# Layer 0's output chain by three groups instead of two waves, and two smaller moves of work in a gated two-layer kernel

**Profiler page.** How to read it: one execution, slowest core, us unless ns; L and a number is a source line. 1 busy time by engine, 2 the same in 40 slices (tenths; PEclk the granted TensorE clock), 3 DMA queues, 4 the chain that set the end, 5 groups by cost and what they waited for, 6 DMA issues and landing times.

```text
span 230.9 us, 5020 instructions
## 1 busy us (share of the span) xinstructions
PE 212.4 (92%) x1835; PEld 162.3 (70%) x1835; DVE 137.6 (60%) x457; ACT 111.4 (48%) x257; POOL 47.3 (20%) x76
## 2 busy tenths in 40 slices
PE   0797999999998899999999999989999998999895
PEld 0673667576677668777685996656656776899894
DVE  5688766566887788577565233647735355555311
ACT  4588385453544643247724664444344545003362
POOL 1702000023303231017640004731300112040000
PEclk9999999999999999999999999999999999999999
DMA  6999940000000232003875321100000000020011
GB/s 196 290 362 424 380 138 3 0 3 0 3 0 4 18 24 16 0 1 119 276 220 172 106 69 46 49 26 0 0 4 3 0 0 3 1 91 3 13 37 45
DMA packets 25791, 18.16 MB, mean 79 GB/s; under 512 B 11566, under 2 KB 22942, under 8 KB 25511
## 3 DMA queue, kind: packets, MB, share of 16 engines
q1 hardware_dynamic: 25255, 16.79, 24.1%
q0 software_dynamic: 512, 1.05, 1.4%
HBM read 14.24 MB, written 3.28 MB: 76 GB/s over the span
## 4 chain that ended last, share of the span: by engine, by line
PE 81%; DVE 9%; ACT 3%; DMA 3%; issue 2%; SPq 1%; POOL 0%; ACTq 0%; DVEq 0%
PE ps_s L310 19%; PE ps_a L310 17%; PE ps_o L427 10%; PE ps_t L303 8%; PE ps_t L310 8%; PE ps_o L534 7%; PE ps_o L310 4%; PE ps_t L747 3%; DMA const<-in_const 3%; PE ps_o L571 2%; DVE mx L1288 2%; PE ps_s L316 2%; DVE st L1209 1%; DVE lin L1274 1%; ACT q L938 1%
## 5 line engine op out<-in xcount | busy, mean ns | idle before, releaser
L1025 ACT ACTIVATE p<-ps_s 103x768 f32<-103x768 f32 x32 | 25.9, 811 | 33.0 <-PE ps_s L310 33.0
L1288 DVE TENSOR_REDUCE mx<-ps_a 128x8 f32<-128x616 f32 x30 | 23.9, 797 | 17.8 <-PE ps_a L310 17.5
L427 PE MATMUL ps_o<-p,vm 103*36 103x128 f32 x384 | 27.1, 277 | 0.0
L427 PEld LDWEIGHTS ps_o<-p,vm 103*36 103x36 f32 x384 | 18.9, 112 | 8.6 <-issue 7.4
L534 PEld LDWEIGHTS ps_o<-moe,p 128*128 128x128 f32 x160 | 19.4, 192 | 3.8 <-issue 3.3
L534 PE MATMUL ps_o<-moe,p 128*128 128x128 f32 x160 | 20.0, 276 | 0.0
L1188 ACT ACTIVATE q<-ps_o,mb 128x128 f32<-128x128 f32 x32 | 9.1, 368 | 21.5 <-PE ps_o L310 14.9
L854 POOL TENSOR_SCALAR nin<-mv 128x2 f32<-128x2 f32 (+2 forms) x15 | 3.2, 214 | 66.6 <-DVE mv L1212 59.9
L855 POOL TENSOR_TENSOR rstd<-nin,neghalf 128x4 f32<-128x4 f32 (+3 forms) x18 | 15.9, 881 | 1.5
L938 ACT ACTIVATE linT<-ps_t 128x128 f32<-128x128 f32 (+2 forms) x26 | 9.8, 379 | 12.5 <-PE ps_t L303 12.5
L310 PE MATMUL ps_s<-q,kblk 64*103 64x128 f32 x192 | 14.4, 282 | 0.5 <-ACT p L1025 0.5
(11 more groups left out here) (218 smaller groups left out, 422.2 us busy)
## 6 DMA issues: line engine op xcount, KB each, us to landing
tw<-in_tw SPq DMA_DIRECT2D x2, 2048.0 KB, 12.3
mw<-in_moe SPq DMA_DIRECT2D x13, 256.0 KB, 3.2
moe<-in_moe SPq DMA_DIRECT2D x2, 1024.0 KB, 9.3
slots_in<-mw SPq DMA_DIRECT2D x1, 832.0 KB, 16.5
x<-in_x SPq DMA_DIRECT2D x1, 512.0 KB, 6.0
base<-in_base SPq DMA_DIRECT2D x2, 256.0 KB, 5.4
slots_out<-mw SPq DMA_DIRECT2D x1, 512.0 KB, 18.0
slots_out<-p SPq DMA_DIRECT2D x8, 64.0 KB, 2.1
```

Source lines behind the costliest of these rows:

```text
L427: ins = pe.matmul(o[64 * r:64 * r + VW, a * TOK:(a + 1) * TOK], vm[layer][:, b, c, a, r, :], p32[0:CH, n % PRING, r, c * TOK:(c + 1) * TOK ...
L1025: act.activation(p32[0:CH, n % PRING, :, :], bank(key)[0:CH, :, 0:NC * TOK], ACT.Exp).then_inc(bank_free(key), 1)
L1288: dve.tensor_reduce(mx[:, b % 3, a, :].rearrange("t (r c) -> t r c", r=SIDES)[:, :, 32:32 + HG], bank(key)[:, :, 0:KEYS].rearrange("t r (h ...
```

**Starting point.**

| | before |
|---|---|
| median of 3 runs | 231.87 us (231.79 to 232.79) |
| the profiled execution | 232.75 us, span 230.9 us |
| PE busy | 212.4 us (92%) |
| DVE busy | 137.6 us (60%) |
| ACT busy | 111.4 us (48%) |
| POOL busy | 47.3 us (20%) |
| chain that ended last | PE 81%, DVE 9%, ACT 3%, DMA 3%, issue 2% |

**Computes.**

```python
x = x + tanh(g_xattn[0]) * L0_xattn(layernorm(x), ctx)   # 16 heads, rms norm + 8 bit quantisation ahead of the output product
x = x + tanh(g_ffn[0])   * L0_ffn(layernorm(x))          # 8 experts, top 2 by a router, silu
x = x + tanh(g_xattn[1]) * L1_xattn(layernorm(x), ctx)   # 16 heads, biases
x = x + tanh(g_ffn[1])   * L1_ffn(layernorm(x))          # weights mixed per batch from mean gates, gelu
```

**Patch.** There are three moves. In layer 0 the output chain goes by groups `POSTS` of 2, 2 and 4 batches, and the first two start at fixed steps of the attention loop. Beside the first experts, the second wave's operations are put elsewhere in the orders of the four engines. Of layer 1, the gate's turn and product for the second group go behind the attention loop, where products without a use stood; and GpSimd takes the root for the first wave's queries ahead of the seventh scatter instead of behind the eighth.

```diff
+POSTS = [(0, 2), (2, 2), (4, 4)]
+SCALED_AT, SQUARES_AT, QUANT_AT, POST_TURN = [6, 10], [7, 11], [8, 12], [12, 13]
...
 # TensorE, in layer 0's loop (POST_STEP is 9)
-                    if layer == 0 and i == POST_STEP + 6:
-                        pe.wait_ge(sem("w0q"), 3)
-                        for half in range(2):
-                            post0_half(half)
...
-                if i == POST_STEP + 5:
-                    turn_post0(0)
+                if i in POST_TURN and i > POST_TURN[0]:
+                    post0(POST_TURN.index(i) - 1)
+                if i in POST_TURN:
+                    turn_post0(POST_TURN.index(i))
+                if i == POST_TURN[1] + 1:
+                    post0(1)
                 if i == POST_STEP + 7:
+                    turn_experts_half(0)
                     values_by_key(0)
                 if i == POST_STEP + 8:
-                    turn_experts_half(0)
+                    turn_experts_half(1)
                     values_by_key(1)
-                if i == POST_STEP + 9:
-                    turn_experts_half(1)
-                    idle_products(1)
...
 # TensorE, the experts
             for n in range(EXPERTS):
-                expert_out(n, beside_expert)
-                if n == 1:
-                    post0(1)
+                expert_out(n)
+                if n == 1:
+                    turn_post0(2)
+                if n == 3:
+                    turn_experts(1)
                 if n + AHEAD < EXPERTS:
                     hidden(n + AHEAD)
-                if n == 2:
-                    turn_experts(1)
+                if n == 1:
+                    post0(2)
+                if n == 3:
+                    route(1)
+                if n == 4:
+                    count_slots()
...
 # TensorE, layer 1
-                    if m < BESIDE and i == step + 3:
+                    if m == 0 and i == step + 3:
                         turn_ffn(m)
-                    if m < BESIDE and i == step + 4:
+                    if m == 0 and i == step + 4:
                         ffn_gate(m)
 
             attention(1, beside_layer1)
-            idle_products(2)
+            turn_ffn(1)
+            idle_products(1)
             turn_post1(LATE + 1)
-            idle_products(2)
+            ffn_gate(1)
             post1(LATE + 1)
...
 # GpSimd
             for pick in range(2):
                 for k in range(WB):
+                    if pick and k == 2:
+                        inverse_root(("q1", 0))
                     pool.indirect_dma_start(
...
-            inverse_root(("q1", 0))
...
 # ScalarE
             act.activation(spare[:, :], tg[:, 0:2], ACT.Silu)
-            squares_post(1)
             hidden(0)
+            squares_post(2)
             hidden(1)
             for n in range(EXPERTS):
+                if n == 1:
+                    turned_post0(2)
+                if n == 3:
+                    turned("moeT", 1)
                 hidden(n + AHEAD)
-                if n == 0:
-                    turned("post0T", 1)
-                if n == 2:
-                    turned("moeT", 1)
...
 # VectorE
-                if i == POST_STEP + 7:
+                if i == POST_TURN[1]:
+                    experts_half(0)
+                if i == POST_TURN[1] + 1:
+                    experts_half(1)
                     experts_norm_half(0)
-                if i == POST_STEP + 8:
+                if i == POST_TURN[1] + 2:
                     experts_norm_half(1)
...
-            post_scaled(1)
             route(0)
-            post_scales(1)
-            post_quantised(1)
+            post_scaled(2)
             route_weights(0)
             for n in range(EXPERTS):
+                if n == 0:
+                    post_scales(2)
+                    post_quantised(2)
                 if n == E0:
                     queries_norm(0)
                 add_expert(n)
-                if n == 0:
+                if n == 1:
                     experts_statistics(1)
-                if n == 1:
+                if n == 2:
                     experts_norm(1)
-                if n == 2:
+                if n == 3:
                     route(1)
...
-                if n == 3:
+                if n == 4:
                     place_slots()
                     route_weights(1)
```

More of the change, by code:

```diff
@@ L73 @@
 Z_Q, Z_K, Z_V, Z_O, Z_ALL = 0, 256, 384, 448, 576
-NORMS = ["ctx0", ("q0", 0), ("q0", 1), ("mid0", 0), ("rms0", 0), ("moe0", 0), ("moe0", 1), ("mid0", 1), ("rms0", 1), ("moe", 1),
+NORMS = ["ctx0", ("q0", 0), ("q0", 1), ("mid0", 0), ("rms0", 0), ("mid0", 1), ("rms0", 1), ("moe0", 0), ("moe0", 1),
+         ("mid0", 2), ("rms0", 2), ("moe", 1),
          ("q1", 0), ("q1h", 0), ("q1h", 1), *(("ffn1", m) for m in range(len(GROUPS)))]
@@ L285, in lin_of, with mid_of @@
             return lin[:, b // WB, b % WB, :]
+        def mid_of(b):
+            return mid[:, b // WB, b % WB, :]
         def flat(v):
@@ L466, in attention, with turn_post0, post0 @@
                     beside(i)
[L468 to L482, removed]
+            def turn_post0(u):
+                pe.wait_ge(sem("lin_post0"), u + 1)
+                first, n = POSTS[u]
+                turn(("post0T", u), "t",
+                     lambda p: [(p[:, k * TOK:(k + 1) * TOK], lin_of(first + k), 128) for k in range(n)])
+            def post0(u):
+                pe.wait_ge(sem("w0q"), 3)
+                wait_read(pe, ("post0T", u))
+                first, n = POSTS[u]
+                product(("post0", u), "t",
+                        lambda p: [(p[:, k * TOK:(k + 1) * TOK], linT[:, tokens(first + k)], w0q[:, Z_O:Z_ALL])
+                                   for k in range(n)])
             def turn_experts_half(half):
@@ L527, in hidden, with expert_out @@
                                    for c in range(CK0)])
-            def expert_out(n, beside):
+            def expert_out(n):
                 wait_read(pe, ("h", n))
@@ L535, in expert_out @@
                                         moe2[:, n % E0, c, :], start=(c == 0), stop=(c == CK0 - 1))
-                    if k == 1:
-                        beside(n)
                 ins.then_inc(bank_full(("y", n)), 1)
@@ L584, in ffn_gate @@
                 first, n = GROUPS[m]
-                product(("gate", m), "t" if m < BESIDE else "o", lambda p: [(p[:, 0:n * TOK], gate1[:, :],
+                product(("gate", m), "o" if m else "t", lambda p: [(p[:, 0:n * TOK], gate1[:, :],
                                                       linT[:, first * TOK:(first + n) * TOK])])
@@ L643, in _ @@
                 hidden(n)
-            def beside_expert(n):
+            for n in range(EXPERTS):
+                expert_out(n)
                 if n == 1:
-                    turn_post0(1)
+                    turn_post0(2)
+                if n == 3:
+                    turn_experts(1)
+                if n + AHEAD < EXPERTS:
+                    hidden(n + AHEAD)
+                if n == 1:
+                    post0(2)
                 if n == 3:
@@ L650, in beside_expert @@
                     count_slots()
-            for n in range(EXPERTS):
-                expert_out(n, beside_expert)
-                if n == 1:
-                    post0(1)
-                if n + AHEAD < EXPERTS:
-                    hidden(n + AHEAD)
-                if n == 2:
-                    turn_experts(1)
             turn_queries(1, 0)
@@ L844, in inverse_root @@
                 n, p = (8, NK) if kind == "ctx0" else (GROUPS[key[1]][1] if kind == "ffn1" else
-                                                        2 if kind in ("moe0", "q1h") else WB, 128)
+                                                        2 if kind in ("moe0", "q1h") else
+                        POSTS[key[1]][1] if kind in ("mid0", "rms0") else WB, 128)
                 if kind in ("ctx0", "rms0"):
@@ L885, in _ @@
             inverse_root(("q0", 1))
+            inverse_root(("mid0", 0))
+            inverse_root(("rms0", 0))
             pool.wait_ge(sem("pv_done"), 7)
@@ L889, in _ @@
                 pool.memset(vm1[:, :, c, :, 0:HG * HD], 0.0).then_inc(sem("v1_cleared"), 1)
-            inverse_root(("mid0", 0))
-            inverse_root(("rms0", 0))
+            inverse_root(("mid0", 1))
+            inverse_root(("rms0", 1))
             for half in range(2):
                 inverse_root(("moe0", half))
-            inverse_root(("mid0", 1))
-            inverse_root(("rms0", 1))
+            inverse_root(("mid0", 2))
             routed(0)
+            inverse_root(("rms0", 2))
             inverse_root(("moe", 1))
@@ L1044, in hidden, with squares_post, turned_post0 @@
                 act.activation(hT[:, n % 2, :, :], bank(("h", n))[:, :, :], ACT.Silu).then_inc(bank_free(("h", n)), 1)
-            def squares_post(w):
-                act.wait_ge(sem("centred"), w + 1)
-                squares(lambda k: mid[:, w, k, :], lambda k: lin[:, w, k, :], ("rms0", w), WB, 128)
+            def squares_post(u):
```

(68 more changed lines are left out.)

**After the run.** The edit saved 1.1% of the run time.

The changed kernel takes 229.46 us (median of 5 runs, 229.28 to 229.57) against 231.87 us before: a ratio of 0.9887, with a 95% interval of 0.9868 to 0.9906. That is 2.41 us less, or 1.1%.

What follows compares the result with a forecast made beforehand. TensorE was taken to bound the kernel, so only its standing still, and work delaying a later wait, could be saved. The terms 1.9 + 0.3 + 0.8 - 0.2 = 2.8 us gave 229.1 us, range 228.0 to 230.8.

Steps and rivals of the forecast that it cites:

- The main cause: Layer 0's end: first wave's chain by pairs, started earlier, saves 1.81 us of waits and idle product, less 0.2: about 1.9 us.
- three to four steps: Layer 0's attention loop: how much earlier the first wave's chain was said to run, by pairs, beside steps where TensorE is full.
- new short waits: Layer 0's end: an allowance of 0.2 us against the gain from the first wave's earlier chain.
- The step that failed in sign: Beside the first experts: waits of 0.44 and 0.33 us shrink, second wave's rounded tiles arriving just about on time; 0.3 us gain.
- The gate of layer 1's second group of batches: Layer 1's end: turn (0.37 us) and gate product (0.63 us) moved behind the loop; 0.8 of 1.0 us gained.
- The scatters: Experts' row loads: slots counted about 2.6 us later and a root between scatters use up the time in hand; 0.2 us loss.
- the rival at 232.0 us: Experts: row loads 2 to 3 us late plus second wave's tile wait take everything back; within 0.5% 0.10, slower 0.04.

**Why the prediction was right, and which terms were not.**

The main cause is the one that the prediction put first. Layer 0's output chain for the first wave (batches 0 to 3) starts earlier and by pairs of batches, inside the attention loop; 1.9 us were forecast for it. Before, TensorE stood 0.29, 1.07 and 0.45 us at layer 0's end for that wave's residual, norm and copy. Now the router's product comes 1.84 us earlier, and with this part of the change alone the kernel took 229.93 us against 231.78 us. That the early start does it, and not the split into pairs by itself or work taken off the tail, is shown by moving the same operations one step of the loop later: TensorE waits 1.31 us for the normalised tiles again, the clock stays at 1.00, and 1.64 of the 1.84 us are lost (231.06 us against 232.23 us).

Two things in that term were read wrongly, though its size was right. The prediction spoke of three to four steps. That fits the first pair's scaling and squares, four steps earlier each; the second pair is turned at step 13 and multiplied at step 14, only one step ahead of where the whole wave was (14 and 15), and that one step made the gain. And 0.2 us was allowed for new short waits, where one wait of 0.56 us came, for a bank.

The step that failed in sign is the second wave (batches 4 to 7) beside the experts. There 0.3 us of gain was counted, since waits of 0.44 and 0.33 us would go. They went, but the stretch of the experts grew by 0.29 us, to 41.31 us. The 0.44 us was never TensorE's to gain: it stood before a weight load while the product ahead still ran, and the turn behind it came 1.72 us after that product's start, as without a wait. The other cost 0.50 us, by starts: eight output products took 1.39 us to the router's product (94.71 to 96.10), against 0.89 us where no wait follows (87.21 to 88.10). In the new order VectorE routes first, and the second wave's scaling, squares, root and rounding follow it; the rounded tiles come 0.70 us after TensorE wants them, and the turn starts 2.64 us behind the output product ahead of it (83.05 to 85.69), where without a wait the next instruction starts 1.78 us behind such a product (88.80 to 90.58). So 0.50 us went and 0.86 us came. The prediction saw these tiles arriving "just about" when their turn is due and should have priced that wait.

That doesn't make the old order better: with it put back the stretch takes 41.34 us and the kernel 229.44 us, no difference. The old order now pays 0.50 us for the router's input and another 0.27 us at the first output product. The second wave's squares stand ahead of ScalarE's first silu there. The first hidden product comes 1.86 us earlier than before, but these squares only 1.52 us (54.61 us after the first scores against 56.13), since their inputs and ScalarE itself come free no sooner; the two do so at the same moment, so which of them holds the squares stays open.

The gate of layer 1's second group of batches was sized at 0.8 us and is worth 0.34. The gain inside the loop was right: the last scores come 0.84 us later when the gate is put back there (230.06 us). What was left out is that the same work is not free behind the loop: that stretch grows by 0.50 us, from 10.94 to 11.44 us. The prediction had named ScalarE's copy and sums there, and allowed 0.2 us. Another order on TensorE doesn't give this back. With the last batch put in front of the moved gate the stretch is 11.47 us: then the sums of the moved group, 0.82 us on ScalarE, stand ahead of the next group's copy, that group's own sums end later, and the last gate product waits 0.66 us for the bank that they read.

The scatters were allowed 0.2 us, for slots counted later and a root among the scatters that together use up the time in hand. They did use it up. The row loads start 2.49 us later, counted from the first scores, while TensorE's need for them came earlier, and the rows' landing now ends last ahead of the weight load for their first turn. That turn isn't later for it, so the cost is nothing that can be seen, and the rival at 232.0 us, by row loads behind TensorE's need, didn't come. What moved the loads is the root's place: with the old order of the second wave beside the experts they start 91.47 us after the first scores with the root behind the scatters and 95.62 us with it among them, 4.15 us later, because GpSimd waits 3.97 us for VectorE's variances with two scatters still to come. With the root there the later slots add nothing: 95.59 us in the changed kernel.

A gain of 0.41 us came that nobody forecast, between layer 1's first query product and its last scores, with the gate's place taken out (64.59 us before, 64.18 us with the gate back in the loop). Of it, 0.36 us is one step of layer 1's loop: in the profiled execution of before VectorE began a maximum 0.47 us after the product's end (170.29 against 169.03 + 0.79), in after 0.12 us. From scores to scores this step takes 3.47 us in before (170.11 to 173.58) and 3.11 us in after (167.52 to 170.63) and in each of the six experiments, to 0.01 us. What held it in that execution, and whether every execution of before has it, stays open: the medians' intervals are wider than this.

So the total of 2.8 us was near 2.41 us partly by luck: the main term was right, 0.3 and 0.8 us became -0.29 and 0.34, and 0.41 us came from a stretch that the change hardly touches.

**What to carry to other kernels.**

When an engine that is full runs into a wait at a stage's end, look for the chain that it waits for and start it earlier, in pieces as soon as their inputs are there; here a single step of the loop decided whether the wait was gone or back. Count that step for the last piece, which the next stage waits for, and not for the first. Work moved from a full loop into a gap behind it has to be followed on every engine that it uses: TensorE's turn and product brought a copy and two sums on ScalarE, and these filled the gap's own chain. A wait before a weight load is a loss only where the product behind it starts late, and the starts of the products tell. An operation that is put ahead of others on an engine holds them until its own input is ready: the root among the scatters held the last two of them. And a stage that starts earlier takes its next chain with it only as far as that chain's inputs move too.

**What was not expected of the hardware.**

A wait can cost more than itself. With the pairs turned two steps later TensorE, at full clock before (1.00), stood still for 2.70 us. The granted clock was 1.00 in the microsecond in which it began again, 0.76 in the next, and 0.50, which is 1.2 GHz of 2.4, in the one after that. Only then came the second wait, of 1.32 us. The clock stayed at 0.50 up to 85 us, was 0.62 from 85 to 86 us and 1.00 behind that. Eight products of the values took 1.91 us instead of 1.04, and the router's product came 5.48 us later than after although the two waits make 4.02 us. The first hidden product followed 1.56 us after the router's instead of 0.85. The fall isn't the same in every execution: of six, the one with a mean clock of 0.978 took 236.37 us and the one with 0.999 took 233.42 us, which is 3.96 us above the changed kernel's median, about what the two waits make. With one wait of 1.31 us the clock stayed at 1.00. The Trainium skill, TensorE: Matmul & The Clock Gate, section What's actually happening, says that a gate sets TensorE's clock by how busy it has lately been, at half or full rate and nothing between; the trace agrees, with stretches at 0.50 and 1.00 and mixed ones only where the clock changes.

The start of the kernel ahead of the first scores took 22.64 to 24.08 us in the eight profiled executions, a spread of 1.44 us in a part that no kernel here changes. Effects of some tenths could be read only after subtracting it: the kernel with the last batch ahead of the moved gate was profiled at 230.69 us and the changed kernel at 229.45, and less this start they are 206.61 and 206.57 us.
